# Norms, gates and route of three batches moved ahead of the last unit's maxima, normed tokens scaled on ScalarE, last bands issued by SyncE

## What was changed

Norms are split. VectorE computes moments (`moments`) and, for a group of batches at once, the inverse root and a bias (`roots`); ScalarE writes the normed tokens as `Identity(scale * x + bias)` (`apply_norm`). The groups are batches 0-1 and 2-3 in the first norm, 0 and 1-3 in the second, 0-2 and 3 in the third. After the first expert layer GpSimd scales and adds the outputs of batches 1 to 3. Moments and roots of batches 0 to 2 of the third norm stand ahead of the last unit's last logits; their gates stand between the pieces of the last unit's softmax, ScalarE's exponentials of that unit follow the gates' evacuations, and `route(1)` comes earlier. SyncE instead of ScalarE issues the last unit's bands, which have eight slots instead of four; ScalarE issues the second layer's first eight tile loads. In the expert pipeline VectorE's bias add precedes the scaling of a later tile. The steps of the last unit and of batch 3 among the tiles move by one or so; the last adds are spread three per tile from tile 38.

```diff
-    NUMERATORS, CPROJ = (6, 10), (8, 12)
-    ADD_X, TURN, GATE, SHIFT, RANK, ROUTE = (9, 13), 16, 17, 18, 20, 21
-    SCATTER_LATE = 27
-    ADD_EARLY = 43
+    NUMERATORS, CPROJ = (7, 11), (9, 13)
+    ADD_X, TURN, GATE, SHIFT, RANK, ROUTE = (10, 14), 17, 18, 19, 20, 21
+    SCATTER_LATE = 25
+    ADD_EARLY = 38
+    NORMS = (((0, 1), (2, 3)), ((0,), (1, 2, 3)), ((0, 1, 2), (3,)))
...
+        def wt_slot(v, n):
+            return YT[:, (n - 4) * BANK:(n - 3) * BANK].rearrange("p (h j) -> p h j", h=HH) \
+                if v == UNITS - 1 and n >= 4 else WT[n % 4]
...
# SyncE
-            skew(UNITS - 1, 1)
-            sp.wait_ge(v_done, UNITS)
             sp.wait_ge(diff_d, QUADS * UNITS)
             load_biases(1)
-            sp.wait_ge(scattered, 16 * (TILES + EARLY))
-            for n in range(SORTED[1]):
+            skew(UNITS - 1, 1)
+            bands(sp, UNITS - 1, ("w0", "w1", "w2", "w3", "w4", "w5", "w6", "w7", "r0", "r1"))
+            for n in range(UNROLL, SORTED[1]):
+                if n == UNROLL + 2:
+                    bands(sp, UNITS - 1, ("r2",))
+                if n == UNROLL + 4:
+                    bands(sp, UNITS - 1, ("r3",))
...
# GpSimd
+            for b in range(1, B):
+                pool.wait_ge(y_loaded[b], 16)
+                tiles = slice(b * TB, (b + 1) * TB)
+                pool.tensor_tensor(YG[:, tiles, :], YG[:, tiles, :], SCORE[:, tiles].unsqueeze(2).broadcast_to(
+                    [P, TB, D]), ALU.mult).then_inc(late_scaled, 1)
+                pool.wait_ge(late_scaled, b)
+                pool.tensor_tensor(X[:, tiles, :], X[:, tiles, :], YG[:, tiles, :], ALU.add).then_inc(late_added, 1)
...
# ScalarE
+            def apply_norm(r, b):
+                act.wait_ge(norm_biased, norm_group(r, [b in batches for batches in NORMS[r]].index(True)))
+                for n in range(b * TB, (b + 1) * TB):
+                    last = act.activation(U[:, n, :], X[:, n, :], ACT.Identity, bias=BIAS[:, n:n + 1],
+                                          scale=ROOT[:, n:n + 1])
+                last.then_inc(norm_ready, 1)
...
-            exponentials(UNITS - 1, 1)
+            for b in range(B - 1):
+                apply_norm(2, b)
             for b in range(B - 1):
                 evacuate(1, b)
+            exponentials(UNITS - 1, 1)
             gate_exponentials(1)
-            bands(act, UNITS - 1)
             act.wait_ge(eid_ready, 2)
+            act.wait_ge(scattered, 16 * (TILES + EARLY))
+            for c in range(UNROLL):
+                load_tile(act, 1, 0, c)
...
# VectorE
-                for t in range(TB):
-                    last = dve.tensor_scalar(U[:, b * TB + t, :], X[:, b * TB + t, :], MOMENTS[:, t, 0:1],
-                                             ROOT[:, t:t + 1], ALU.subtract, ALU.mult)
-                last.then_inc(norm_ready, 1)
+                dve.scalar_tensor_tensor(bias, MOMENTS[:, first:last, 0], -1.0, root, ALU.mult, ALU.mult
+                                         ).then_inc(norm_biased, 1)
...
             def expert(ph, i, c, held):
-                if inside(ph, i, c + 2):
-                    ...
-                    dve.tensor_scalar(XST[k], XT[ph][k], COLS[:, E:E + 1], None, ALU.mult).then_inc(xt_ready, 1)
                 if inside(ph, i, c + 1):
...
+                if inside(ph, i, c + 2):
...
+                    dve.tensor_scalar(XST[k], XT[ph][k], COLS[:, E:E + 1], None, ALU.mult).then_inc(xt_ready, 1)
+                    if c < UNROLL or ph > 0:
+                        expert_of(dve, ph, i, c + 2, held)
...
+            dve.wait_ge(b_used, QUADS * UNITS - 1)
+            for b in range(B - 1):
+                moments(2, b)
+            dve.wait_ge(flat_written, 16 * (UNITS - 1))
+            roots(2, 0, True)
             task(15, 1, UNITS - 2, B - 1)
             logits(UNITS - 1, 1, 3)
             for m in (0, 1):
                 task(m, 0, UNITS - 1, B - 1)
-            dve.wait_ge(flat_written, 16 * (UNITS - 1))
-            for b in range(B - 1):
-                norm(2, b, True)
-                if b == 0:
-                    task(2, 0, UNITS - 1, B - 1)
             route(1)
...
# TensorE
-            for m in range(5):
-                piece(m, 0, UNITS - 1, B - 1)
-            for b in range(B - 1):
-                gate(1, b)
+            piece(0, 0, UNITS - 1, B - 1)
+            for b in (0, 1):
+                turn(2, b)
+            piece(1, 0, UNITS - 1, B - 1)
+            gate_matmuls(1, 0, 1)
+            turn(2, 2)
+            for b in (1, 2):
+                gate_matmuls(1, b, 1)
+            piece(2, 0, UNITS - 1, B - 1)
             ranks(1)
-            for m in range(5, 10):
+            for m in range(3, 10):
                 piece(m, 0, UNITS - 1, B - 1)
```

More of the change, by code:

```diff
@@ L137, in prog @@
         PARTS = AF[4][:, 1448:1496].rearrange("p (n k) -> p n k", k=6)
-        MOMENTS = AF[4][:, 1496:1512].rearrange("p (n k) -> p n k", k=2)
-        ARG, ROOT, STEP = (AF[4][:, 1512 + 8 * k:1520 + 8 * k] for k in range(3))
+        STEP = AF[4][:, 1448:1496]
+        ARG = AF[4][:, 1496:1528]
+        MOMENTS = AF[4][:, 1920:1984].rearrange("p (n k) -> p n k", k=2)
+        ROOT, BIAS = AF[4][:, 1984:2016], AF[4][:, 2016:2048]
         MARKS = [AF[2][:, 0:SORTED[0] * E], AF[5][:, GTAT[2]:GTAT[2] + (EARLY + E) * E],
@@ L211, in prog @@
         norm_newton = sem("norm_newton")
+        norm_biased = sem("norm_biased")
+        late_scaled = sem("late_scaled")
+        late_added = sem("late_added")
         norm_ready = sem("norm_ready")
@@ L271, in prog @@
         wt_ready = sem("wt_ready")
-        band_written = [sem(f"band_written{i}") for i in range(4)]
+        band_written = [sem(f"band_written{i}") for i in range(TB)]
         bw_loaded = [sem(f"bw_loaded{i}") for i in range(2)]
@@ L320, in expert_of, with norm_group, bands @@
             return held[t]
+        def norm_group(r, g):
+            return sum(len(groups) for groups in NORMS[0:r]) + g + 1
+        def wt_slot(v, n):
+            return YT[:, (n - 4) * BANK:(n - 3) * BANK].rearrange("p (h j) -> p h j", h=HH) \
+                if v == UNITS - 1 and n >= 4 else WT[n % 4]
         def band_slot(v, n):
             return LTS_BW[n - 2] if v == UNITS - 1 and n >= 2 else BWF[n % 2]
-        def bands(queue, v):
-            for op in ("w0", "w1", "w2", "w3", "r0", "w4", "w5", "r1", "w6", "w7", "r2", "r3"):
+        def bands(queue, v, ops=("w0", "w1", "w2", "w3", "r0", "w4", "w5", "r1", "w6", "w7", "r2", "r3")):
+            for op in ops:
                 n = int(op[1])
@@ L334, in bands @@
                                      ap=[[HH * BANDW + 1, KEYS], [BANDW, HH], [1, HORIZON]])
-                        queue.dma_start(to, WT[n % 4][z * KEYS:(z + 1) * KEYS, :, :]
-                                     ).then_inc(band_written[n % 4], 16)
+                        queue.dma_start(to, wt_slot(v, n)[z * KEYS:(z + 1) * KEYS, :, :]
+                                     ).then_inc(band_written[n], 16)
                 else:
                     for blk in (2 * n, 2 * n + 1):
-                        queue.wait_ge(band_written[blk % 4], 32 * (2 * v + blk // 4 + 1))
+                        queue.wait_ge(band_written[blk], 32 * (v + 1))
                     if v == UNITS - 1 and n >= 2:
@@ L349, in bands, with load_tile @@
                                  ).then_inc(bw_loaded[n % 2], 16)
+        def load_tile(queue, ph, i, c):
+            queue.dma_start(XS[c], xs_d[bass.ds((UNROLL * i + c) * P, P), :] if ph == 0 else
+                            xs_d[(UNROLL * i + c) * P:(UNROLL * i + c + 1) * P, :]).then_inc(x_arrived[c], 16)
         block = ctx.enter_context(nc.Block())
@@ L407, in _ @@
                     sp.dma_start(WC[row:row + HS, hh, :], W_cproj[first:first + HS, :]).then_inc(w_loaded, 16)
-            def load_tile(ph, i, c):
-                sp.dma_start(XS[c], xs_d[bass.ds((UNROLL * i + c) * P, P), :] if ph == 0 else
-                             xs_d[(UNROLL * i + c) * P:(UNROLL * i + c + 1) * P, :]).then_inc(x_arrived[c], 16)
             def load_outputs(ph, b):
@@ L420, in sorted_tiles @@
                 for c in range(UNROLL):
-                    load_tile(0, 0, c)
+                    load_tile(sp, 0, 0, c)
                 with sp.Fori(0, LOOPS) as i:
@@ L425, in sorted_tiles @@
                         sp.wait_ge(y_stored[c % 4], 16 * (2 * i + c // 4 + 1))
-                        load_tile(0, i + 1, c)
+                        load_tile(sp, 0, i + 1, c)
                 for k in range(4):
@@ L431, in _ @@
             sorted_tiles()
+            for b in range(B):
+                sp.wait_ge(y_loaded[b], 16)
             clear_sorted()
@@ L449, in store @@
             def store(b):
-                sp.wait_ge(ffn_added, B + b + 1)
+                sp.wait_ge(ffn_added, b + 2)
                 sp.dma_start(out[b].rearrange("(n p) d -> p n d", p=P),
@@ L475, in _ @@
                         load_outputs(1, b)
```

(110 more changed lines are left out.)

## The computation

```python
x = x + 0.5 * ffn(layernorm(x))
x = x + attention(layernorm(x))
x = x + 0.5 * ffn(layernorm(x))

def ffn(x):                      # 8 experts, top 1, hidden width 512
    xn = x * rsqrt(mean(x * x) + 1e-6) * rms_w
    scores = softmax(xn @ gate_w.T)
    e, s = argmax(scores), max(scores)
    return s * (silu(xn @ W1[e] + b1[e]) @ W2[e] + b2[e])

def attention(x):                # 16 heads, a window of 64 keys
    strain = disp[key] - disp[query]
    logits = gelu(strain @ W_strain + rel @ W_pos) @ W_bond \
             - 10 * sigmoid(gelu(strain @ W_dmg + b_dmg) @ W_dmg_out + b_dmg_out)
    return (softmax(logits) @ values) @ W_cproj
```

## Baseline

| what | us |
|---|---|
| median of three runs (lowest, highest) | 1522.71 (1522.47, 1525.21) |
| the profiled execution's own time | 1528.18 |
| its span in the trace | 1526.3 |
| DVE (VectorE) busy | 1109.8 (73%) |
| ACT (ScalarE) busy | 1092.7 (72%) |
| POOL (GpSimd) busy | 1059.0 (69%) |
| PE (TensorE) busy | 1045.0 (68%) |
| chain that ended last: POOL, ACT, PE, DVE, issue, DMA | 43%, 14%, 13%, 12%, 11%, 3% |

### Profiler output for the unedited kernel

How to read it: one execution, slowest core, us unless ns; L and a number is a source line. 1 busy time by engine, 2 the same in 40 slices (tenths; PEclk the granted TensorE clock), 3 DMA queues, 4 the chain that set the end, 5 groups by cost and what they waited for, 6 DMA issues and landing times.

```text
span 1526.3 us, 24106 instructions
## 1 busy us (share of the span) xinstructions
PE 1045.0 (68%) x9170; PEld 551.0 (36%) x9171; DVE 1109.8 (73%) x1729; ACT 1092.7 (72%) x512; POOL 1059.0 (69%) x293
## 2 busy tenths in 40 slices
PE   5238924666768777877876886877787776247874
PEld 4138811112224223323322432332332335137764
DVE  7515567767897897987989789798798866415544
ACT  1015513999999989989999999998999971023442
POOL 0444414999899889979989989988998940612352
PEclk9999966999999899999999999989999996569997
DMA  8111170000352236038037134413804754781133
GB/s 266 34 49 57 53 256 1 0 0 1 111 90 77 86 62 131 7 105 142 25 111 109 59 104 73 102 56 70 152 1 112 116 159 128 97 137 38 39 100 92
DMA packets 131513, 130.10 MB, mean 85 GB/s; under 512 B 74537, under 2 KB 110802, under 8 KB 130386
## 3 DMA queue, kind: packets, MB, share of 16 engines
q1 hardware_dynamic: 117010, 112.36, 31.5%
q10 hardware_dynamic: 9536, 6.29, 2.8%
q0 software_dynamic: 4864, 10.00, 2.3%
HBM read 72.18 MB, written 56.44 MB: 84 GB/s over the span
## 4 chain that ended last, share of the span: by engine, by line
POOL 43%; ACT 14%; PE 13%; DVE 12%; issue 11%; DMA 3%; DVEq 1%; ACTq 1%; POOLq 0%; SPq 0%
POOL A L536 40%; ACT A L600 6%; ACT A L606 5%; PE ACC L1159 3%; PE CT L1144 3%; POOL sorted_tokens L510 2%; DMA band<-R 2%; DVE A L867 2%; ACT A L577 1%; PE ACC L1202 1%; DVE LT L750 1%; DVE A L912 1%; DVE X L883 1%; DVE A L724 1%; PE MX L1253 1%
## 5 line engine op out<-in xcount | busy, mean ns | idle before, releaser
L536 POOL TENSOR_TENSOR A<-DPAD 128x4092 f32<-128x4092 f32 (+5 forms) x96 | 692.0, 7228 | 74.8 <-PE ACC L1202 74.2
L1202 PE MATMUL ACC<-A,WSEL 128*32 128x512 f32 (+15 forms) x4032 | 505.1, 617 | 188.6 <-ACT A L600 158.8
L912 DVE SCALAR_TENSOR_TENSOR A<-SPAD,PCOL,CT 128x1022 f32<-128x1022 f32 (+15 forms) x504 | 596.8, 1245 | 48.2 <-PE ACC L1202 47.9
L600 ACT ACTIVATE A<-A,BDMG 128x3072 f32<-128x3072 f32 (+15 forms) x128 | 456.2, 3564 | 20.0 <-POOL A L536 19.2
L606 ACT ACTIVATE A<-A 128x3072 f32<-128x3072 f32 (+15 forms) x128 | 444.4, 3472 | 24.5 <-DVE A L912 24.5
L1202 PEld LDWEIGHTS ACC<-A,WSEL 128*32 128x32 f32 x4032 | 114.1, 112 | 465.4 <-issue 216.3
L536 POOL TENSOR_TENSOR A<-DPAD,DNOW 128x3072 f32<-128x3072 f32 (+3 forms) x32 | 218.4, 6825 | 57.2 <-DVE DPAD L896 50.2
L519 POOL DMA_INDIRECT expert_outputs<-A x88 | 85.5, 971 | 189.1 <-DVE A L877 184.9
L577 ACT ACTIVATE A<-A 128x512 f32<-128x512 f32 x88 | 55.4, 630 | 154.5 <-DVE A L867 152.3
L510 POOL DMA_INDIRECT sorted_tokens<-LT,A x64 | 62.2, 972 | 95.7 <-DVE A L833 76.8
L867 DVE TENSOR_TENSOR A<-CT,COLS 128x512 f32<-128x512 f32 x88 | 60.9, 692 | 45.6 <-issue 32.8
(11 more groups left out here) (177 smaller groups left out, 1192.1 us busy)
## 6 DMA issues: line engine op xcount, KB each, us to landing
R<-band SPq DMA_DIRECT2D x28, 1024.0 KB, 7.7
exponentials<-LT SPq DMA_DIRECT2D x8, 2080.0 KB, 6.3
R<-exponentials SPq DMA_DIRECT2D x8, 2048.0 KB, 12.6
band<-R SPq DMA_DIRECT2D x112, 128.0 KB, 7.2
sorted_tokens<-R SPq DMA_DIRECT2D x2, 3096.0 KB, 13.7
A<-sorted_tokens SPq DMA_DIRECT2D x88, 64.5 KB, 1.9
LT<-expert_outputs SPq DMA_DIRECT2D x8, 512.0 KB, 5.9
band<-V SPq DMA_DIRECT2D x1, 4096.0 KB, 21.9
```

Source lines behind the costliest of these rows:

```text
L536: pool.tensor_tensor(DQ[m % 2][:, 0:n, lo:T], one, other, ALU.subtract).then_inc(diff_d, 1)
L600: act.activation(quad, quad, ACT.Gelu, bias=BDMG[:, :], scale=-1.0 if negated(m) else 1.0).then_inc(gelu_d, 1)
L912: last = dve.scalar_tensor_tensor(BQ[m % 2][:, i, lo:T], SPAD[:, PAD - back:PAD - back + T - lo], PCOL[:, HORIZON - 1 - j:HORIZON - j], SP ...
L1202: last = pe.matmul(sums[32 * q:32 * q + 32, cols], WSEL[:, kind, k, :], src, start=(k == 0), stop=(k == 3), tile_position=(0, 32 * q), ski ...
```

## On the chip

Faster: a run takes 1.7% less time than it did.

After the change the kernel took 1497.92 us, the median of five runs (1496.09 to 1505.09); before, 1522.71 us on the same chip (1521.52 to 1525.43). The ratio is 0.9834, with a 95% interval of 0.9816 to 0.9853: 24.8 us faster, where 1460 us was forecast. The profiled execution after took 1505.09 us, its span is 1502.9 us. It lies 7.2 us above its median, the one before 5.5 us, so the two traces can be set side by side, with some 2 us between them that is not the change's.

What follows compares the result with a forecast made beforehand. The prediction took a serial chain across engines at the seams, not the attention, as the bound, with the largest term behind the last unit; its terms (27, 10, 4, 10, 5, 3, 4) sum to 63 us, giving 1460 us, range 1437 to 1484.

Steps and rivals of the forecast that it cites:

- The route some 20 us earlier: Behind the last unit: moments and roots in VectorE's idle gap, scaling on ScalarE, start the route some 20 us earlier.
- The maxima: Behind the last unit: the maxima slip by about 3 us, off the chain.
- The tiles 27 us earlier: Second layer's start: scatter and bands start earlier and no longer hold up ScalarE, so tiles start about 27 us sooner.
- 10 us from the split second norm: After the first expert layer: splitting four serial adds and norms over GpSimd, VectorE and ScalarE gives 10 us.
- 4 us from the first norm: First norm: about 4 us with the later score, less than the second because gates follow each other there.
- 10 us from the reordered tiles: Expert layers: bias add waits 0.49 us on its register load's issue; reordered pipeline gives 10 us over 88 tiles.
- 12 us from the spread adds, batch 3's norm and the earlier late scatter: Second expert layer: 5 us for spread adds, 3 us for batch 3's norm, 4 us for the earlier late scatter.
- The named way to the other side: Exponentials and SyncE's queue delay bands and loads; 88 tiles 0.5 us longer (44 us); near 1530 us; slower: chance 0.02.

## Afterwards

### Why the prediction was wrong

The direction was right and the size was not: 63 us were forecast and about 25 came. Of the 38 us that are missing, the tiles' start, the second norm, the first norm and the reordered tiles lack 8 to 10 us each. The main cause of the measured gain is the order behind the last unit: with moments and roots in VectorE's gap and the gates between the softmax's pieces, the first tile of the second layer starts 93.5 us after the last gelu instead of 110.3, and with that order alone put back the kernel took 1514.2 us instead of 1497.9. The second cause lies in the tiles of that layer, 145.7 us instead of 157.7; with the adds in one block and the late scatter two outputs later again, the kernel took 1507.2 us. Against these gains of 16.3 and 9.3 us stands a loss in the first two norms: with the first norm's roots taken batch by batch and the second norm's adds on VectorE the kernel took 1492.7 us, 5.2 us less than the change. That leaves some 4 us of the 24.8 for the rest.

Point by point:

- *The route some 20 us earlier.* Right: 19.6 us, counted from the last gelu (46.6 us to the route's first reduction before, 27.0 after). Of it, 16.2 us reached the scatter, since VectorE then waits 2.8 us for the value products and about 1 us more for the ranks, now placed inside the route. The maxima slipped by 4.6 us, where 3 were forecast.
- *The tiles 27 us earlier, because the lag between the last early scatter and the tile loads would shrink once the bands started early and no longer held up ScalarE.* This is the step that failed most: the DMA engines were rightly named as the limit, but an earlier start was counted as if it emptied them. The seam gave 16.8 us. From the scatter's issue to the first scaled tile it took 22.4 us, as before (23.0), because the bands moved forward together with the scatter and kept the DMA engines at work for the same 44 us (a mean share of 1.18 after, 1.21 before). With the bands issued by ScalarE again the kernel took 1499.3 us and the tile came at the same place (93.3 us after the gelu, 93.5 with SyncE), so ScalarE had cost nothing that shows; with the bands held until the scatter had landed, the lag fell to 5.0 us, but the numerators then came 36.4 us after the first tile instead of 24.3, and the kernel took 1494.5 us. A full resource does not empty because its work is issued earlier. The Trainium skill's page "DMA: Bandwidth & Descriptors", section "Issuing engines are not separate DMA queues", says that DMAs of all issuing engines share the same 16 engines and that spreading them saves only issue time; the unchanged tile start with either issuer agrees.
- *10 us from the split second norm.* Nothing came (44.5 us from the first add to the attention, 44.7 before). The forecast took the engines to be independent. While GpSimd scales and adds, VectorE's root steps on eight columns stand still to the end of GpSimd's operation, up to 2.19 us instead of 0.17, so that the roots of batch 0 took 11.6 us (2.6 with GpSimd idle); and ScalarE's 24 scalings, 9.34 us, follow the last roots in series. With the adds back on VectorE the stretch to the attention took 42.2 us. The Trainium skill's "GPSIMD Engine Reference", section "Specifications", says that GpSimd's memory interfaces are shared with VectorE and that instructions with two on-chip inputs or in a two-port mode contend; the trace agrees, as the two-input steps were held (1.82 and 2.19 us) and the batch statistics (1.65 us for eight) were not. Two single-input steps with constants were held too (1.80 and 1.82 us); no run shows in which mode they ran.
- *4 us from the first norm.* It lost 4.3 us. In groups of two the first turn of tokens waits for two batches' moments, and ScalarE scales both ahead of the first evacuation, while gates follow each other in a chain. With roots taken batch by batch, and the scaling still on ScalarE, the route started at 40.7 us instead of 44.8 (40.5 before).
- *10 us from the reordered tiles, where the bias add waited 0.49 us for its register load.* None. That wait went, and a ring of up projection, bias add and scaling took its place: 2.32 us a tile, against 2.34 with the old order, with which the kernel took 1499.7 us.
- *12 us from the spread adds, batch 3's norm and the earlier late scatter.* Right in sum, 12.0 us less for the second layer's tiles, but not term by term: with adds in one block and the late scatter later, all of the 6.8 us lost in the trace lie behind the block of adds (5 forecast), the two tiles around batch 3's norm got 3.8 us shorter (3 forecast), and what the late scatter's place gave (4 forecast) does not show. That the sum came out is in part luck, as the same tiles' code took 139.9 to 145.7 us in four traces.

The named way to the other side, exponentials and SyncE's queue holding the tiles and a pipeline slower by 0.5 us a tile, did not come about: from the route's first reduction to the first add, the first layer's 40 tiles took 164.3 us instead of 163.2, 0.03 us a tile.

### What to carry to other kernels

Work out a seam's gain from the resource that is full in it, not from the engine that waits last: if the DMA engines are at work from the first write to the first use, an earlier start moves the block. Here only putting the bands behind the tile loads shortened the wait, from 22.4 to 5.0 us, and most of that came back where the bands were needed. Before work is given to GpSimd, look at which VectorE operations run beside it; here steps of 0.17 us took up to 2.19 us, because they waited for the end of GpSimd's operation. When a wait is taken off a pipeline, follow the ring that remains once round before counting the wait as gain.

### What the runs showed of the hardware that was not expected

A VectorE operation on 128x8 elements took 0.17 us alone and 1.80 to 2.19 us in the five cases in which a GpSimd operation on 128x1024 elements was already running, each time ending within 0.05 us of GpSimd's. It happened to two-input operations and to single-input ones with constants (1.80 and 1.82 us), and not to the batch statistics (1.65 us for eight beside GpSimd, 1.64 without). In the attention, where GpSimd's operations are 7.2 us long, VectorE's differences, one of whose inputs lies in the matmul accumulators, took 1245 ns on average before and 1246 after, and none took more than 1282.
